# Attention and scan kernel: setup products moved behind the attention, value bias added at the turned copy, first context loaded in two halves

## The diff under test

- The 16 products with `mean_weight` (8 products of two passes) go. The program probabilities are loaded in another layout, GpSimd adds them up in three additions, and one product with `sel_batch` gives all four means.
- The product that turned the value bias into a row goes with `bo`. The bias `bv` is added where the turned attention output is copied out of PSUM, in two instructions, one for each half, for the first block (ScalarE) and the seven later ones (VectorE). GpSimd adds `b_o` to the residual rows in one instruction, which no longer waits for a setup product.
- The copies of the setup input pass from ScalarE to VectorE, and its product to a place behind `logits(2, 1)`; the program's rows and the scan's bias are made behind `logits(3, 1)`. The two `keep_clock_before` products go.
- Context 0 is loaded in two halves on two queues. The copy of its second half goes from ScalarE to VectorE. Its chunks, and those of the first states, are normalised and transposed one by one.
- Values of batch 3 are projected after `scores(2, 1)`; the first-block scores of batch 3 come before.
- VectorE keeps the last maxima in the midst of the first block's norm.

```diff
@@ -223,14 +229,15 @@
         singles = [("context", 0), ("x", 0), ("keys", 0), ("queries", 0), ("values", 0), ("context", 1), ("keys", 1), ("x", 1),
                    ("turned", 0), ("queries", 1), ("context", 2), ("values", 1), ("turned", 1), ("x", 2), ("keys", 2),
                    ("context", 3), ("queries", 2), ("turned", 2), ("values", 2), ("x", 3), ("keys", 3), ("turned", 3),
-                   ("queries", 3), ("values", 3), ("turned", 4), ("first", 3), ("setup", 0), ("turned", 5),
-                   ("first values", 0), ("firstT", 3), ("turned", 6), ("setup", 1), ("turned", 7), ("setup", 2)]
+                   ("queries", 3), ("first", 3), ("turned", 4), ("values", 3), ("turned", 5),
+                   ("first values", 0), ("firstT", 3), ("turned", 6), ("setup", 0), ("turned", 7)]
 
         def bank_number(what, n):
 
-            if (what, n) == ("setup", 2):
-                return 1
-            return singles.index((what, n)) % 2
+            i = singles.index((what, n))
+            if i < singles.index(("queries", 3)):
+                return i % 2
+            return 1 if what in ("first", "firstT", "setup") or (what, n) == ("turned", 5) else 0
 
         def bank_of(what, n):
             return bank[bank_number(what, n)]
...
@@ -260,14 +267,14 @@
             def load_x(b):
                 sp.dma_start(x_in[:, b], x[b].rearrange("(c p) h -> p c h", p=P)).then_inc(x_loaded[b], 16)
 
-            load_c(0)
+            sp.dma_start(c_in[:, 0, 0], ctx_in[0, 0:P]).then_inc(c_first[0], 16)
             sp.dma_start(vecs[:], vectors).then_inc(vecs_in, 16)
             sp.dma_start(wkv[:], wkvT).then_inc(wkv_in, 16)
             for b in range(1, B):
                 load_c(b)
                 load_x(b)
             sp.dma_start(packed[:], pack).then_inc(pack_in, 16)
-            sp.dma_start(prob_in[:], probs.rearrange("b (p c) s -> p b (c s)", p=P)).then_inc(progs_in, 16)
+            sp.dma_start(prob_in[:], probs.rearrange("b (k t) s -> (b k) t s", k=TO)).then_inc(progs_in, 16)
             sp.dma_start(wprogT[:], wprog).then_inc(progs_in, 16)
             sp.dma_start(row_in[:], rows.unsqueeze(0).broadcast_to([P, 2, H])).then_inc(rows_in, 16)
             for b in range(B):
...
@@ -311,21 +318,29 @@
                     deviations(b, 0, x_moments[b], x_rstd[b])
                     normalise(x_in, b, 0, x_rstd[b], x_normed[b])
 
-            pool.wait_ge(setup_done, 2)
+            pool.wait_ge(progs_in, 16 * 2)
+            pool.tensor_tensor(prob_in[:, 0:4], prob_in[:, 0:4], prob_in[:, 4:8], ALU.add).then_inc(probs_summed, 1)
+            pool.wait_ge(probs_summed, 1)
+            pool.tensor_tensor(prob_in[:, 0:2], prob_in[:, 0:2], prob_in[:, 2:4], ALU.add).then_inc(probs_summed, 1)
+            pool.wait_ge(probs_summed, 2)
+            pool.tensor_tensor(prob_part[:], prob_in[:, 0], prob_in[:, 1], ALU.add).then_inc(probs_summed, 1)
+            pool.wait_ge(rows_in, 16)
             pool.wait_ge(resid_in, 16 * B)
-            for first, last in ((0, 1), (1, NK)):
-                pool.tensor_tensor(resid[:, first:last], resid[:, first:last],
-                                   bo[:].unsqueeze(1).broadcast_to([P, last - first, H]), ALU.add).then_inc(resid_pre, 1)
+            pool.tensor_tensor(resid[:], resid[:], row_in[:, 0].unsqueeze(1).broadcast_to([P, NK, H]), ALU.add)\
+                .then_inc(resid_pre, 1)
 
             for k in range(NK):
                 pool.wait_ge(stats2_done, k + 1)
                 pool.tensor_tensor(rstd2[:], rstd2[:], minus_half[:, 0:1], ALU.pow).then_inc(pool_pow2, 1)
 
                 pool.wait_ge(norm2_done, k + 1)
+                if k == 0:
+                    pool.wait_ge(setup_done, 3)
                 pool.tensor_tensor(resid[:, k], resid[:, k], mod[:], ALU.add).then_inc(base_done, 1)
 
         @block.scalar
         def _(act):
+            act.dma_start(c_in[:, 0, 1], ctx_in[0, P:T]).then_inc(c_first[1], 16)
             act.dma_start(x_in[:, 0], x[0].rearrange("(c p) h -> p c h", p=P)).then_inc(x_loaded[0], 16)
             act.dma_start(wq[:], wqT).then_inc(wq_in, 16)
             act.wait_ge(consts_dve, 2)
...
@@ -336,7 +351,7 @@
 
                 act.wait_ge(vecs_in, 16)
                 act.wait_ge(cT_psum, b + 1)
-                for k in range(NG):
+                for k in range(NG if b else 1):
                     last = act.activation(cnT[b % 2][:, k], bank_of("context", b)[:, k], ACT.Identity,
                                           scale=g1[:, k:k + 1], bias=beta1[:, k:k + 1])
                 last.then_inc(cT_done, 1)
...
@@ -382,16 +397,9 @@
 
             def turn_first():
                 act.wait_ge(oT_psum, 1)
-                act.activation(oT_first[:], turn_bank, ACT.Identity).then_inc(oT_done, 1)
-
-            def setup_input():
-                act.wait_ge(setup_psum, 1)
-                nat = bank_of("setup", 0)[:, 0, 0:NG * S].rearrange("p (k s) -> p k s", k=NG)
-                for k in range(NG):
-                    act.activation(wu[:, k], nat[:, k], ACT.Identity, scale=g2[:, k:k + 1])
-                act.activation(wu_raw[:], nat, ACT.Identity)
-                act.activation(prob_meanT[:], bank_of("setup", 0)[0:PR, 1, 0:B].unsqueeze(2).broadcast_to([PR, B, TO]),
-                               ACT.Identity).then_inc(setup_done, 1)
+                for g in range(NG):
+                    last = act.activation(oT_first[:, g], turn_bank[:, g], ACT.Identity, bias=bv[:, g:g + 1])
+                last.then_inc(oT_done, 1)
 
             def first_exponentials():
                 act.wait_ge(first_bias_done, 1)
...
@@ -431,9 +439,8 @@
             queries(3)
             exponentials(1, 1, 0)
             exponentials(1, 1, 1)
+            first_exponentials()
             keep_values(3)
-            setup_input()
-            first_exponentials()
             exponentials(2, 0, 0)
             exponentials(2, 0, 1)
             keep_first()
...
@@ -454,16 +461,19 @@
         def _(dve):
             dve.memset(minus_half[:], -0.5).then_inc(consts_dve, 1)
             dve.memset(table_seed[:], 0.0).then_inc(consts_dve, 1)
-            dve.memset(mean_weight[:], 1.0 / T).then_inc(consts_dve, 1)
             dve.memset(ones[:], 1.0).then_inc(consts_dve, 1)
+            dve.memset(sel_batch[:], 0.0).then_inc(sel_zero, 1)
+            dve.wait_ge(sel_zero, 1)
+            for b in range(B):
+                dve.memset(sel_batch[TO * b:TO * b + TO, b:b + 1], 1.0 / T).then_inc(sel_zero, 1)
             dve.memset(v_aug[:, :, :, :, HD:HV], 1.0).then_inc(v_ones, 1)
             dve.memset(yu[0:S, 0, :, 0:1], 0.0).then_inc(y_ready, 1)
-            dve.wait_ge(consts_dve, 4)
+            dve.wait_ge(consts_dve, 3)
             dve.tensor_copy(ones_r[:], ones[:]).then_inc(ones_done, 1)
 
             def statistics(src, b, first, loaded, stat, moments):
-                dve.wait_ge(loaded, 16)
                 for c in range(NC):
+                    dve.wait_ge(loaded[c % len(loaded)], 16)
                     ins = dve.bn_stats(stat1[:, b, first + c], src[:, b, c])
                 ins.then_inc(stat, 1)
                 dve.wait_ge(stat, 1)
...
@@ -475,10 +485,10 @@
                     .then_inc(moments, 1)
 
             def context_statistics(b):
-                statistics(c_in, b, 2, c_loaded[b], c_stat[b], c_moments[b])
+                statistics(c_in, b, 2, [c_loaded[b]] if b else c_first, c_stat[b], c_moments[b])
 
             def state_statistics(b):
-                statistics(x_in, b, 0, x_loaded[b], x_stat[b], x_moments[b])
+                statistics(x_in, b, 0, [x_loaded[b]], x_stat[b], x_moments[b])
 
             def maximum(s, g, u):
 
...
@@ -497,15 +507,17 @@
                 dve.wait_ge(rstd, 1)
                 for c in range(NC):
                     m = first + c
-                    last = dve.tensor_scalar(src[:, 0, c], src[:, 0, c], mv1[:, 0, m, 0:1], rstd1[:, 0, m:m + 1],
-                                             ALU.subtract, ALU.mult)
-                last.then_inc(done, 1)
+                    dve.tensor_scalar(src[:, 0, c], src[:, 0, c], mv1[:, 0, m, 0:1], rstd1[:, 0, m:m + 1],
+                                      ALU.subtract, ALU.mult).then_inc(done, 1)
 
             context_statistics(0)
             state_statistics(0)
             normalise(c_in, 2, c_rstd[0], c_normed[0])
             normalise(x_in, 0, x_rstd[0], x_normed[0])
             dve.wait_ge(vecs_in, 16)
+            dve.wait_ge(cT_psum, 1)
+            dve.tensor_scalar(cnT[0][:, 1], unit[0][:, 0], g1[:, 1:2], beta1[:, 1:2], ALU.mult, ALU.add)\
+                .then_inc(c_second_half, 1)
             dve.wait_ge(xT_psum, 1)
             for k in range(NG):
                 last = dve.tensor_scalar(xnT[0][:, k], bank_of("x", 0)[:, k], g1[:, k:k + 1], beta1[:, k:k + 1],
...
@@ -536,18 +548,26 @@
 
             def keep_turned(k):
                 dve.wait_ge(laterT_psum, NJ * k)
```

(145 more changed lines are left out.)

## The computation

```python
# per core: builder_state x, base_state ctx: (4, 256, 256); program_probs: (4, 256, 64); NH = 8 heads of HD = 32
def _mha(q_in, kv_in, W_qkv, b_qkv, W_o, b_o):
    Wq, Wk, Wv = jnp.split(W_qkv, 3, axis=0)
    bq, bk, bv = jnp.split(b_qkv, 3, axis=0)
    ...
    scores = jnp.einsum('bhqd,bhkd->bhqk', q, k) * (1.0 / np.sqrt(HD))
    attn = jax.nn.softmax(scores, axis=-1)
    out = jnp.einsum('bhqk,bhkd->bhqd', attn, v)
    out = out.transpose(0, 2, 1, 3).reshape(q_in.shape)
    return out @ W_o.T + b_o

residual = builder_state
x = _layernorm(builder_state, g1, beta1)
base_n = _layernorm(base_state, g1, beta1)
x = residual + _mha(x, base_n, W_qkv, b_qkv, W_o, b_o)
residual = x
xn = _layernorm(x, g2, beta2)
U = (xn @ W_in.T + b_in) @ Bmat
def step(s, u_t):
    s = jax.nn.silu(s @ A.T) + u_t
    return (s, s)
_, states = jax.lax.scan(step, zeros, U.transpose(1, 0, 2))       # 256 steps, one after the other
ssm_out = jnp.einsum('tbs,sh->bth', states, Cmat)
mod = program_probs.mean(axis=1) @ W_prog.T + b_prog
return residual + ssm_out + mod[:, None, :]
```

## Where the time went without the edit

| quantity | value |
|---|---|
| time, median of 3 | 210.69 us (210.45 to 211.02) |
| profiled execution's own time | 209.79 us |
| its span on the slowest core (core 6) | 207.7 us |
| spans of cores 0, 3, 4, 7 | 204.1, 204.0, 204.6, 204.1 us, mean granted clock 0.995 to 0.999 |
| spans of cores 1, 2, 5, 6 | 206.9, 206.8, 206.6, 207.7 us, mean granted clock 0.986 or 0.987 |
| TensorE busy on core 6 | 196.7 us (95%) |
| VectorE, ScalarE, GpSimd busy | 66.8, 79.6, 36.3 us |
| scan's first product on core 6 | at 74.80 us |
| granted clock on core 6, 11.4 to 13.0 us | 0.50 |

### Profiler output for the unedited kernel

How to read it: one execution, slowest core, us unless ns; L and a number is a source line. 1 busy time by engine, 2 the same in 40 slices (tenths; PEclk the granted TensorE clock), 3 DMA queues, 4 the chain that set the end, 5 groups by cost and what they waited for, 6 DMA issues and landing times.

```text
span 207.7 us, 8209 instructions; the slowest of 8 cores (204.0 to 207.7 us)
## 1 busy us (share of the span) xinstructions
PE 196.7 (95%) x3746; PEld 123.1 (59%) x3746; DVE 66.8 (32%) x179; ACT 79.6 (38%) x319; POOL 36.3 (17%) x45
## 2 busy tenths in 40 slices
PE   7599999999999889999999999999999999999992
PEld 7477778777777556566566556546547546343231
DVE  1665954542519512324224123114113112200000
ACT  2033387656561653333333333333333333333330
POOL 2239976000008200200201101100100200200000
PEclk9969999999999999999999999999999999999997
DMA  5999400000000000000001000000000001000000
GB/s 111 291 269 233 119 0 0 3 0 5 0 3 3 3 3 3 3 3 28 3 3 28 3 5 28 3 3 28 3 5 28 6 0 32 0 3 27 3 0 25
DMA packets 5682, 6.85 MB, mean 33 GB/s; under 512 B 464, under 2 KB 5136, under 8 KB 5648
## 3 DMA queue, kind: packets, MB, share of 16 engines
q1 hardware_dynamic: 5232, 5.81, 10.4%
q10 hardware_dynamic: 416, 0.52, 1.1%
HBM read 5.28 MB, written 1.05 MB: 30 GB/s over the span
## 4 chain that ended last, share of the span: by engine, by line
PE 90%; DMA 3%; DVE 3%; ACT 2%; issue 1%; DVEq 0%; ACTq 0%
PE unit L859 33%; PE unit L1073 12%; PE bank L808 6%; PE bank L682 4%; PE bank L872 4%; PE unit L896 4%; PE unit L733 4%; PE unit L714 4%; PE bank L692 4%; PE bank L700 4%; DMA c_in<-in_ctx 3%; PE unit L907 2%; PE bank L665 2%; PE bank L852 2%; PE bank L802 1%
## 5 line engine op out<-in xcount | busy, mean ns | idle before, releaser
L859 PE MATMUL unit<-packed 128*32 128x192 f32 (+3 forms) x510 | 111.5, 313 | 0.0
L451 ACT ACTIVATE yu<-unit 64x4 f32<-64x4 f32 x255 | 43.5, 170 | 84.8 <-PE unit L1073 84.8
L1073 PEld LDWEIGHTS unit<-yu,packed 128*32 128x32 f32 x1020 | 36.8, 108 | 58.9 <-ACT yu L451 50.2
L1073 PE MATMUL unit<-yu,packed 128*32 128x4 f32 x1020 | 59.2, 183 | 0.6 <-DVE yu L612 0.6
L859 PEld LDWEIGHTS unit<-packed 128*32 128x32 f32 x510 | 42.6, 110 | 0.0
L808 PE MATMUL bank<-v_aug,probs_exp 128*32 128x33 f32 x896 | 31.6, 202 | 0.0
L322 POOL TENSOR_TENSOR rstd<-rstd,minus_half 128x1 f32<-128x1 f32 x8 | 4.4, 552 | 97.7 <-DVE rstd L602 97.7
L487 DVE TENSOR_REDUCE neg_max<-unit 128x4 f32<-128x1024 f32 x16 | 19.0, 1221 | 3.5 <-PE unit L714 3.5
L808 PEld LDWEIGHTS bank<-v_aug,probs_exp 128*32 128x32 f32 x896 | 19.7, 110 | 0.4 <-issue 0.4
L376 ACT ACTIVATE probs_exp<-unit 128x1024 f32<-128x1024 f32 x16 | 15.8, 1022 | 4.8 <-PE unit L737 4.8
L896 PE MATMUL unit<-packed,oT 128*32 128x128 f32 x224 | 12.3, 281 | 0.0
(11 more groups left out here) (115 smaller groups left out, 202.0 us busy)
## 6 DMA issues: line engine op xcount, KB each, us to landing
c_in<-in_ctx SPq DMA_DIRECT2D x4, 256.0 KB, 8.6
resid<-in_x SPq DMA_DIRECT2D x4, 256.0 KB, 9.5
out<-out_sb SPq DMA_DIRECT2D x8, 128.0 KB
x_in<-in_x SPq DMA_DIRECT2D x3, 256.0 KB, 8.8
packed<-in_pack SPq DMA_DIRECT2D x1, 736.0 KB, 10.7
wkv<-in_wkvT SPq DMA_DIRECT2D x1, 512.0 KB, 8.3
x_in<-in_x ACTq DMA_DIRECT2D x1, 256.0 KB, 6.3
wq<-in_wqT ACTq DMA_DIRECT2D x1, 256.0 KB, 7.4
```

Source lines behind the costliest of these rows:

```text
L451: act.activation(yu[0:S, t // TO, :, t % TO], z_bank, ACT.Silu).then_inc(y_ready, 1)
L859: pe.matmul(clock_bank[:, 0:columns], aT2[:, 0:HD], woT[:, 0, 0:columns], start=True, stop=True, tile_position=(0, P - HD))
L1073: z = pe.matmul(z_bank[HD * i:HD * i + HD], aT2[:, HD * i:HD * i + HD], yu[:, (t - 1) // TO, :, (t - 1) % TO], start=True, stop=True, tile ...
```

## Forecast, written ahead of the run

Until the scan the kernel was taken as bound by TensorE's program order; 0.9 + 1.06 + 0.8 + 0.5 + 0.3 - 0.6 = 3.0 us saved gave 207.7 us, range 205.7 to 209.3.

## Measured

Change in run time: +2.6%.

| | before | after |
|---|---|---|
| time, median | 210.86 us (209.66 to 211.62, 6 runs) | 216.55 us (215.73 to 217.28, 6 runs) |
| ratio | 1 | 1.0264, 95% interval 1.0203 to 1.0326 |
| span of the profiled execution | 207.7 us | 213.7 us |
| pairs of cores at a mean granted clock of about 0.86 | none in the profile | 12 of 24 pairs in 6 runs, one to three in every run |

A forecast was written before the change was run, and what follows sets the result against it.

The forecast's parts named there:

- the clock at the start: First keys before the scan: 3.41 us at half clock against 1.97 for the next; 0.3 us counted as won back.
- the split load: Load of the first context at the start: may bring its first half earlier, but the states queue behind; nothing counted.
- the half-clock keys: First keys on TensorE: 1.4 us might be won if the gap in its work shrinks enough; 0.3 us counted.
- The way to slower that was named: At the start, states land about 1 us later and queries run at half clock: 211.9 us; slower had chance 0.04.
- The products taken out of the middle: TensorE's chain before the scan: 0.9, 1.06 and 0.8 us saved, less 0.3 for waits the missing products covered.
- the program mean: TensorE before the scan: one product of about 0.1 us replaces 16 taking 1.04 us, saving 0.9 us.
- the bias rows: TensorE before the scan: the value bias turned into rows goes entirely, saving 1.06 us.
- the clock keepers: Two products ahead of the norm's transposes, 0.83 us: two late products stand there instead, saving 0.8 us.
- new waits: Before the scan: waits that the missing products had covered now show, costing 0.3 us.
- The copy by halves: First context's copy at the start, 1.03 us on ScalarE: giving a half to VectorE saves about 0.5 us.
- The turned copy in the scan: Copy of the turned values, 424 ns, becomes two instructions seven times beside the scan: 0.3 us lost in stretched steps.
- the 0.8 us counted for the start: Start of the kernel: 0.5 us for sharing the first context's copy and 0.3 for first keys at a better clock.

## Looking back

### Why the prediction was wrong

The prediction was 207.7 us (205.7 to 209.3), faster with a chance of 0.90; measured were 216.55 us, 2.6% slower.

**Main cause.** Loading the first context in two halves made the granted clock of TensorE fall to 0.81 on one to three pairs of cores in every run. With one load in its place and all else of the change kept, the kernel took 208.4 us; with the new start alone, in the kernel before, it took 219.4. With one load, one core of each pair (cores 0 and 1, 2 and 3, and so on) gets the context 0.6 to 2.7 us later than the other, its TensorE idles for 1.1 us or more ahead of the transposes, and it runs the first keys wholly or partly at half clock. With two loads the context came to both cores of a pair within 1 us in the profile of the changed kernel. The four cores that fell were at full clock, stood idle for 0.2 to 1.7 us, on three of them until the key weights landed, and then started at once at 1.00. Then, 4 to 5 us later, the granted clock of the pair went to 0.81, for some 160 us. This happened to 12 of 24 pairs, and the time is that of the slowest core. In the profiled execution it cost 8.4 us between the keys and the scan (67.4 against 59.1 on a core that kept its clock) and 2.0 us in the scan (130.7 against 128.7).

**The step that failed: the clock at the start.** The prediction took the split load as worth nothing in either direction and the half-clock keys, 3.41 us against 1.97, as a pure loss, of which 0.3 us might be won back. The row was read rightly; what it did for the kernel was not. No pair with a core at half clock in its first keys was seen to fall in the profiles. Making the keys of every core start at half clock, by dropping the 13 products on the identity that TensorE runs from 1.5 us on, ahead of the first transposes, gave 207.7 us with both loads and no fallen pair, though on a chip where no kernel fell; making every core wait 2.2 us at full clock ahead of its keys, with one load, gave 220.7 us and 13 of 20 fallen. With one load and products on the identity in place of that wait, measured on another chip, it was 208.8 us and 0 of 16. The full clock for the first keys, 1.4 us that the prediction held possible as a gain, came on cores 0 to 3 of the profiled execution, and went along with the fall that cost them about 10 us.

**The way to slower that was named** was another: states landing 1 us later and queries at half clock, for 211.9 us. In the changed kernel the states landed 4.4 to 6.5 us into the span on the eight cores, against 4.4 to 7.0 us before, and no core's queries ran at half clock (1.73 us on core 0). On core 0 the first keys waited for their weights instead, which landed at 10.0 us.

**The products taken out of the middle** came out about as summed. Expected were 0.9 for the program mean, 1.06 for the bias rows and 0.8 for the clock keepers, less 0.3 of new waits, in all 2.5 us; measured between the first keys and the scan, on cores that kept their clock, were 62.0 before and 59.1 after, 2.9 us. The mean's product takes 0.21 us in the chain for 1.04 before; the other terms were not measured one by one.

**The copy by halves.** Expected was 0.5. The kernel with one load took 208.4 us with the copy by halves and the chunks one by one, and 208.8 with both put back; the 0.4 between the medians is within the spread of the runs, so no gain was shown for it.

**The turned copy in the scan** was mis-sized. Expected were 0.3 us for seven copies that become two instructions each. The copy took 424 ns; the two take 0.61 us together. Core 6 of the changed kernel around one of the seven, with the steps of ScalarE (L458) before and after:

```profile
88.78 0.61 DVE L552 TENSOR_SCALAR oT<-bank,vecs 128x128 f32<-128x128 f32 x2 [0.58 <-PE bank L888]
...
89.43 0.17 ACT L458 ACTIVATE yu<-unit 64x4 f32<-64x4 f32 x1 [0.33 <-PE unit L1085]
89.44 0.16 PEld L912 LDWEIGHTS unit<-packed,oT 128*32 128x32 f32 x8 [0.15 <-DVE oT L552]
...
90.11 0.17 ACT L458 ACTIVATE yu<-unit 64x4 f32<-64x4 f32 x1 [0.51 <-PE unit L1085]
```

The products wait 0.15 us for the copy, and the step after takes 0.68 us (89.43 to 90.11) where the others take 0.50. On this core exactly seven steps take 0.68 us, one behind each split copy, and none does in the kernel before. Seven times 0.18 is 1.26 us; the scan grew from 127.5 to 128.7 us, by 1.2. With the new start alone and the copy in one instruction it took 127.5 us where the clock held, with the start put back and the copy split 128.7. The copy had just fitted into the slack: nearly all of the 0.19 us added was paid in each of the seven. With 1.2 for 0.3, the sum would have been 208.6 us, near the 208.4 of the kernel with one load. That is luck in part: the 0.8 us counted for the start was not shown, and the middle gave 0.4 more than summed.

**What stays open.** Filling the gap with products on the identity, without moving the keys much, left 9 of 24 pairs at 0.81, one of them in the profiled execution only from 64 us on. Whether a gap of one core is enough, how short it may be, and what else can set it off in the middle was not settled. Whether a start at half clock keeps the pairs up on a chip where the changed kernel falls was not run. That it is current that the chip limits was not measured here.

### What to carry to other kernels

Look at the granted clock of all cores, stretch by stretch, before a stage is made tighter: a core at half clock may be what lets its pair keep the full one. Here the first keys at half clock cost 1.6 us on a core (3.62 against 1.99), and a fall cost about 10. When an all-core kernel starts its first dense products on all cores at once after a short wait, try it with that start at half clock, or with no wait ahead of it, and count over several runs how many cores fall. Work beside a step loop is free only up to the instruction that the next step's products wait for: measure that margin before an instruction is split in two.

### What the runs showed of the hardware

- A third level of the granted clock, 0.81, came 4 to 5 us after the first dense products at full clock and stayed for 159 to 162 us on the 13 pairs that fell at the start in the profiles, in five different kernels, short stretches at 0.50 aside; it ended during a scan of small products. The cores of a pair fell together, pairs of a die apart.
- It was a matter of chance as well: with the same kernel 1 to 3 of 4 pairs fell, and the kernel before, which hardly ever falls, did so on 3 of 108 pairs.
- The clock column is not to be trusted ahead of its first change: without the products on the identity at the start, it showed 1.00 while the first keys took 3.62 us, half speed by their durations, against 1.97 to 1.99.
- With products on the identity that kept TensorE busy up to the keys, no pair fell in 32, with one load or two, and the keys ran at full clock.
